# Transposed loads begun a batch earlier, weight loads moved to another queue, and maxima by matmul, in an attention plus mixture-of-experts kernel

## The edit

The transposed loads for the logits begin in the last batch, one per group, into seven buffers in place of four; the first two shared units read the first of these in place of loads of their own. The maxima over the partitions, of the shared weights and of the experts' weights, are found by a TensorE transpose, a VectorE reduction and a TensorE matmul with ones, in place of GpSimd's reductions. The expert weights are issued by ScalarE's queue, two matrices per unit in units 2 to 13 (before: by SyncE's, three per unit, one after the other); the searches for their maxima begin at unit 8 in place of 10. The scatters of the slot table no longer wait for these, and the table is read back before the stores of unit 29 in place of after those of unit 30. In the prologue, GpSimd does the first deviations and the reduction of the weights ahead of its masks, and VectorE and ScalarE take their steps in another order.

```diff
         xtl.append(xn[:].rearrange("p t c -> p (t c)").bitcast(F16).rearrange("p (c n) -> p c n", c=2 * CC))
+        xtl += [qkh, qkl, qkf[:].rearrange("p i t -> p (i t)").bitcast(F16).rearrange("p (c n) -> p c n", c=2 * CC)]
...
-        LOADS_AT, FIRST_AT, SCALE_AT, SECOND_AT = 2, 10, 19, 20
+        LOADS_AT, FIRST_AT, SCALE_AT, SECOND_AT = 2, 8, 17, 18
...
-        PREP_MAX, PREP_TOP, PREP_SCALE, PREP_SUM = (0, 4), (1, 0), (1, 1), (1, 1)
+        PREP_MAX, PREP_TOP, PREP_SPREAD, PREP_SCALE, PREP_SUM, PREP_TAKE = (0, 4), (1, 0), (1, 1), (1, 1), (1, 2), (1, 3)
...
+        def columns_of(q):
+
+            return (0, 16) if q == 0 else (6, 16) if q == NB - 1 else (1 + (q - 1) % 5, 16 * ((q - 1) // 5) + 16)
...
+                        if cur and not nxt and s == M_SP + 1:
+                            logit_columns(g)
                         if not cur:
-                            if prev and g == s == 0:
-                                for q in range(3):
+                            if prev and (g, s) == (0, M_SP + 1):
+                                for q in range(NG, 6):
                                     logit_columns(q)
                             k = drain_slot(b, g, s)
-                            if k % 2 == 1 and 3 <= (k + 3) // 2 < NB - 1:
-                                logit_columns((k + 3) // 2)
+                            if k % 2 == 1 and 6 <= (k + 7) // 2 < NB - 1:
+                                logit_columns((k + 7) // 2)
...
                     sp.wait_ge(S["stats_taken"], NB)
...
                 elif q == 2:
                     sp.wait_ge(S["xnT_in"], 2 * NB)
-                elif q > 2:
-                    sp.wait_ge(S["lg_in"], 2 * (q - 3) + 2)
+                elif q in (3, 4):
+                    for j in range(2):
+                        sp.wait_ge(qk_stored[j], 32 * NB)
+                elif q == 5:
+                    sp.wait_ge(S["qkl_done"], 4 * NB)
+                elif q > 5:
+                    sp.wait_ge(S["lg_in"], 2 * (q - 5) + 2)
                 for j in range(2):
                     sp.wait_ge(xhl_stored[j], 16 * (q + 1))
-                sp.dma_start_transpose(xtl[q % 3], xhl_d[4 * P * q:4 * P * (q + 1), :]).then_inc(xtl_loaded[q % 3], 16)
+                at, _ = columns_of(q)
+                sp.dma_start_transpose(xtl[at][:], xhl_d[4 * P * q:4 * P * (q + 1), :]).then_inc(xtl_loaded[at], 16)
...
             def columns(u):
-                if u >= 4:
+                if u >= 6:
                     sp.wait_ge(S["u_in"], 2 * (u - 4) + 2)
                 sp.dma_start_transpose(xts[:, u % 4], xhl_d[2 * P * u:2 * P * (u + 1), :]).then_inc(xts_loaded[u % 4], 16)
...
-            def load_matrix(e, k):
-                if 3 * e + k > 0:
-                    sp.wait_ge(S["w_exp"], 48 * e + 16 * k)
-                (off, n), src = MATS[k], (Wg, Wu, Wd)[k]
-                dst = wraw[:, e + 1, off // 2:off // 2 + n]
-                w = src[e].rearrange("(c p) n -> p c n", p=P)
-                sp.dma_start(dst.rearrange("p (c n) -> p c n", n=w.shape[2]), w).then_inc(S["w_exp"], 16)
-
-            columns(0)
-            sp.dma_start_transpose(xtl_end, xhl_d[NTOK - 4 * P:NTOK, :]).then_inc(xtl_loaded[3], 16)
-            for u in range(1, 4):
+            columns(2)
+            sp.dma_start_transpose(xtl_end, xhl_d[NTOK - 4 * P:NTOK, :]).then_inc(xtl_loaded[6], 16)
+            for u in range(3, 6):
                 columns(u)
             for n in range(ROWS_AHEAD):
                 residual_rows(n)
...
             for u in range(SH_UNITS):
-                if u == SH_UNITS - 1:
+                if u == SH_UNITS - 3:
+                    for k in range(3):
+                        sp.wait_ge(scattered[k], 32 * len(range(k, TILES, 3)))
+                    sp.dma_start(tok_rows[:].rearrange("p n o -> p (n o)"), tok_d.rearrange("(p n) o -> p (n o)", p=P)
+                                 ).then_inc(S["rows_in"], 16)
+                if u == SH_UNITS - 2:
                     for k in range(4):
                         gathered_columns(k)
-                if u == LOADS_AT:
-                    sp.wait_ge(S["lg_in"], TILES // 2)
-                if u + 4 < SH_UNITS:
+                if 2 <= u < SH_UNITS - 4:
                     columns(u + 4)
                 for n in (2 * u, 2 * u + 1):
                     store(n)
                     if n + ROWS_AHEAD < TILES:
                         residual_rows(n + ROWS_AHEAD)
-                for e, k in expert_parts(u, LOADS_AT, 3):
-                    load_matrix(e, k)
-                if u == SH_UNITS - 2:
-                    for k in range(3):
-                        sp.wait_ge(scattered[k], 32 * len(range(k, TILES, 3)))
-                    sp.dma_start(tok_rows[:].rearrange("p n o -> p (n o)"), tok_d.rearrange("(p n) o -> p (n o)", p=P)
-                                 ).then_inc(S["rows_in"], 16)
...
+            def input_rstd(n):
+
+                pool.wait_ge(S["var_done"], n + 1)
+                pool.sem_inc(S["pool_passed"], 1)
+                nc.gpsimd.tensor_tensor(rstd[:], mv[:, :, 1], neghalf[:], ALU.pow).then_inc(S["rstd_done"], 1)
+
+            pool.wait_ge(S["pool_const"], 2)
+            input_rstd(0)
+
+            pool.wait_ge(S["attn_w"], 1)
+            nc.gpsimd.partition_all_reduce(qk_top[:], qk_max[:], P, RMAX).then_inc(S["qk_topped"], 1)
+
             link.link(pool, nc.gpsimd.memset(mask[:], 0.0))
             link.link(pool, nc.gpsimd.memset(pick[:], 0.0))
...
-            def input_rstd(n):
-
-                pool.wait_ge(S["var_done"], n + 1)
-                pool.sem_inc(S["pool_passed"], 1)
-                nc.gpsimd.tensor_tensor(rstd[:], mv[:, :, 1], neghalf[:], ALU.pow).then_inc(S["rstd_done"], 1)
-
-            input_rstd(0)
-            pool.wait_ge(S["attn_w"], 1)
-            nc.gpsimd.partition_all_reduce(qk_top[:], qk_max[:], P, RMAX).then_inc(S["qk_topped"], 1)
...
-                        if not cur and prev and (g, s) == PREP_TOP:
-
-                            pool.wait_ge(S["gprep"], 1)
-                            nc.gpsimd.partition_all_reduce(top[:, 1:3, :], top[:, 1:3, :], P, RMAX
-                                                           ).then_inc(S["topped"], 1)
...
-            for t in range(BEFORE_MAX):
-                scatter(t)
-            pool.wait_ge(S["wmax_done"], 3 * E)
-            nc.gpsimd.partition_all_reduce(top[:, 0, 0:3], run3[:], P, RMAX).then_inc(S["topped"], 1)
-            for t in range(BEFORE_MAX, TILES):
+            for t in range(TILES):
                 scatter(t)
...
             def prologue():
-                act.wait_ge(S["pool_const"], 3)
                 for t in range(NT):
                     normalise(0, 0, t)
                 for c in range(2):
                     xn_high(0, c, XN_BANK[c])
-                act.wait_ge(S["scales_done"], 1)
-                for i in range(4):
+                act.wait_ge(S["scales_done"], 2)
+                for i in range(2):
                     first_high(i)
                 for t in range(NT):
                     normalise(1, 1, t)
+                for i in range(2, 4):
+                    first_high(i)
...
+            def load_matrices(n):
+
+                if n == 0:
+                    act.wait_ge(S["lg_in"], TILES // 2)
+                    act.wait_ge(S["u_in"], 4)
+                    act.wait_ge(S["lo_done"], 2 * NB)
+                    for stored in (*x1_stored, *xhl_stored):
+                        act.wait_ge(stored, 16 * NB)
+                else:
+                    act.wait_ge(S["w_exp"], 32 * n)
+                for m in (2 * n, 2 * n + 1):
+                    e, k = m // 3, m % 3
+                    (off, size), src = MATS[k], (Wg, Wu, Wd)[k]
+                    dst = wraw[:, e + 1, off // 2:off // 2 + size]
+                    w = src[e].rearrange("(c p) n -> p c n", p=P)
+                    nc.scalar.dma_start(dst.rearrange("p (c n) -> p c n", n=w.shape[2]), w).then_inc(S["w_exp"], 16)
...
+                if LOADS_AT <= u < LOADS_AT + 3 * E // 2:
+                    load_matrices(u - LOADS_AT)
...
                 variance(0)
-                input_shift(0)
-
...
                 link.link(dve, nc.vector.tensor_tensor(rope_t[:, 1], od, sinv, ALU.mult))
+                input_shift(0)
                 nc.vector.tensor_tensor(ev, ev, cosv, ALU.mult)
...
-                dve.wait_ge(S["biascols"], 1)
-                nc.vector.tensor_copy(bcol[:], ps_m[:, 0:4])
+                dve.wait_ge(S["attn_w"], 2)
                 link.link(dve, nc.vector.tensor_copy(wah[:], wa[:, 0:2, :]))
                 nc.vector.tensor_tensor(wal[:], wa[:, 0:2, :], wah[:].bitcast(F32),
                                         ALU.subtract).then_inc(S["scales_done"], 1)
+                dve.wait_ge(S["biascols"], 1)
+                nc.vector.tensor_copy(bcol[:], ps_m[:, 0:4]).then_inc(S["scales_done"], 1)
 
             def prologue_qkv():
```

(117 more changed lines are left out.)

## The computation

```python
# x: (16, 512, 256) float32; 16 heads; 8 experts, top 2; inner width 512
x = x + attention(layernorm(x))        # rotary by head index, causal softmax, output projection
xf = layernorm(x).reshape(8192, 256)
xn = layernorm(xf) * ln_scale + ln_bias
probs = softmax(xn @ gate_w.T)
p, idx = top_k(probs, 2);  p = p / (p.sum(-1) + 1e-5)
w = sum_k(p[:, k] * onehot(idx[:, k]))
swiglu = lambda z, g, u, d: (silu(z @ g) * (z @ u)) @ d
out = swiglu(xf, sWg, sWu, sWd)        # shared expert, every token
for e in range(8):
    out = out + w[:, e] * swiglu(xf, Wg[e], Wu[e], Wd[e])
x = x + out
```

## Where the time went without the edit

| stretch (us) | stage | PE busy, us | granted clock | DMA busy share |
|---|---|---|---|---|
| 0 to 50 | start | 14.55 | 1.00 | 0.23 |
| 50 to 100 | first batch | 32.44 | 0.76 | 0.32 |
| 700 to 720 | a steady batch | 19.81 | 1.00 | 0.32 |
| 720 to 740 | last batch | 16.30 | 1.00 | 0.35 |
| 740 to 760 | last batch | 14.82 | 0.91 | 0.08 |
| 760 to 800 | drain | 23.50 | 0.66 | 0.32 |
| 800 to 850 | drain, logits | 30.96 | 0.63 | 1.04 |
| 850 to 900 | shared units | 47.77 | 1.00 | 0.48 |
| 900 to 950 | shared units | 41.24 | 0.93 | 0.67 |
| 950 to 1000 | shared units | 44.15 | 0.93 | 0.65 |
| 1000 to 1050 | shared units | 46.77 | 1.00 | 0.42 |
| 1100 to 1698 | end of shared, routed | 570.93 | 0.99 | 0.53 |

### Its profile

How to read it: one execution, slowest core, us unless ns; L and a number is a source line. 1 busy time by engine, 2 the same in 40 slices (tenths; PEclk the granted TensorE clock), 3 DMA queues, 4 the chain that set the end, 5 groups by cost and what they waited for, 6 DMA issues and landing times.

```text
span 1698.1 us, 42367 instructions
## 1 busy us (share of the span) xinstructions
PE 1530.8 (90%) x14770; PEld 1112.7 (66%) x14771; DVE 1053.5 (62%) x1850; ACT 836.7 (49%) x1257; POOL 897.6 (53%) x1125
## 2 busy tenths in 40 slices
PE   2589999999999999975598799979999999999996
PEld 1345555555555555533486688868888888888885
DVE  5567888888888888874277677753333333333332
ACT  1266667676666766653132225534444444444442
POOL 1145555555555555542204537756666666666662
PEclk9799999999999999995699999989999999999999
DMA  2322333333333333324946744435555555556552
GB/s 62 112 89 88 113 108 105 109 112 104 114 111 101 113 113 101 101 70 90 210 134 185 211 100 104 101 91 93 104 99 102 97 105 98 99 102 98 104 82 35
DMA packets 285962, 181.29 MB, mean 107 GB/s; under 512 B 163313, under 2 KB 276465, under 8 KB 285810
## 3 DMA queue, kind: packets, MB, share of 16 engines
q1 hardware_dynamic: 255602, 143.50, 30.8%
q0 software_dynamic: 30208, 35.81, 13.3%
HBM read 84.04 MB, written 60.30 MB: 85 GB/s over the span
## 4 chain that ended last, share of the span: by engine, by line
PE 72%; DVE 9%; DMA 6%; issue 4%; SPq 3%; ACT 3%; POOL 2%; POOLq 0%; DVEq 0%; ACTq 0%
PE bank L1538 21%; PE pair_s L1800 14%; PE bank L1671 8%; PE pair_t L1800 7%; PE bank L1800 7%; PE pair_s L1598 5%; PE pair_t L1645 3%; PE bank L1706 3%; SPq L435 2%; ACT prob L879 2%; PE bank L1687 1%; PE pair_s L1618 1%; DVE top L1438 1%; DVE mx L1143 1%; POOL prob L678 1%
## 5 line engine op out<-in xcount | busy, mean ns | idle before, releaser
L879 ACT ACTIVATE prob<-pair_t 128x1024 f32<-128x1024 f32 x320 | 327.7, 1024 | 233.1 <-PE pair_t L1645 228.3
L678 POOL TENSOR_SCALAR_AFFINE_SELECT prob<-prob 128x256 f32<-128x256 f32 (+1 forms) x448 | 200.7, 462 | 327.1 <-ACT prob L879 324.5
L807 POOL DMA_INDIRECT out_x<-ysb,tok_rows x136 | 218.9, 1609 | 164.2 <-ACT ysb L997 117.5
L973 ACT CAST early<-early 128x512 f16<-128x512 f32 (+1 forms) x208 | 125.1, 602 | 327.4 <-DVE early L1464 327.4
L1464 DVE SCALAR_TENSOR_TENSOR early<-pair_s,h_s,sg 128x512 f32<-128x512 f32 (+1 forms) x104 | 75.8, 729 | 243.8 <-PE pair_s L1800 224.2
L1470 DVE TENSOR_TENSOR early<-early 128x512 f16<-128x512 f32 (+1 forms) x208 | 139.8, 672 | 140.1 <-ACT early L973 140.1
L1800 PE MATMUL pair_s<-xt,wbuf 128*128 128x256 f16 (+1 forms) x1728 | 195.4, 268 | 9.2 <-DMA xt<-xrow 9.2
L765 POOL DMA_INDIRECT tok_d<-tok_w,dest_i x128 | 136.9, 1070 | 110.4 <-DVE dest_i L1391 56.8
L1538 PE MATMUL bank<-wbuf,early 128*128 x1632 | 190.3, 273 | 4.7 <-issue 3.3
L1671 PE MATMUL bank<-prob,v_op 128*32 128x512 f32 (+3 forms) x2048 | 182.0, 451 | 5.4 <-POOL prob L678 5.1
L1800 PEld LDWEIGHTS pair_s<-xt,wbuf 128*128 x1728 | 164.1, 98 | 30.0 <-issue 9.8
(11 more groups left out here) (253 smaller groups left out, 2733.6 us busy)
## 6 DMA issues: line engine op xcount, KB each, us to landing
q_op<-qk_d SPq DMA_DIRECT2D x192, 64.0 KB, 2.4
k_op<-qk_d SPq DMA_DIRECT2D x192, 64.0 KB, 2.4
x_in<-in_L_attn_x SPq DMA_DIRECT2D x16, 512.0 KB, 4.0
qk_d<-qkh SPq DMA_DIRECT2D x32, 256.0 KB, 2.2
qk_d<-qkl SPq DMA_DIRECT2D x32, 256.0 KB, 2.4
xres<-in_L_attn_x SPq DMA_DIRECT2D x16, 512.0 KB, 4.5
x_d<-x SPq DMA_DIRECT2D x32, 256.0 KB, 2.1
xhl_d<-xhl SPq DMA_DIRECT2D x32, 256.0 KB, 2.5
```

The source lines that it names most:

```text
L678: last = nc.gpsimd.affine_select(out=v, in_=v, compare_op=ALU.is_ge, fill=0.0, base=0, pattern=[[0, v.shape[1]], [1, P]], channel_multipli ...
L807: pool.indirect_dma_start(out=out, out_offset=bass.IndirectOffsetOnAxis(ap=tok_rows[:, k, 0:1], axis=0), in_=ysb[:, k % ROWS_AHEAD], in_of ...
L879: nc.scalar.activation(prob[:, half, u].rearrange("p a n -> p (a n)"), pair_t[:].rearrange("p a n -> p (a n)"), ACT.Exp, scale=exp_by).the ...
```

## On the chip

Run time went down by 2.2%.

The kernel after took 1662.84 us (median of 8 runs, 1660.61 to 1665.92), the kernel before 1700.63 us beside it (1694.52 to 1705.05): a ratio of 0.9778, with a 95% interval of 0.9761 to 0.9796, or 37.8 us less by the medians.

A forecast was written before the change was run, and what follows sets the result against it. TensorE was taken to set the pace in steady batches and units, the change acting only where it waits. Terms of 9, 16, 10, 8 and 2 us sum to 45 of 1701, put a little higher: 1654 us, range 1632 to 1680.

The forecast's parts named there:

- Start: Prologue: bias matmuls leave the path, rotation no longer waits behind GpSimd's masks, second batch's deviation starts earlier; 9 us.
- Drain: Last batch to first shared unit: shift rows sooner, no wait for last store, six logits' loads done ahead; 16 us net.
- two losses against it: In the drain: a transposed load between the last batch's operand loads, and late first residual rows; counted within 16 us net.
- Shared units: Weights leave SyncE's queue, which held the units' columns some 35 us; searches still limit eight units by VectorE; 10 us.
- Slot table: End of the shared units: the table, read at 1123.93, comes before the last unit is done; 8 us.
- Clock: A steadier granted clock gives 2 us; the sum was put a little higher for the clock.
- The way to the other side: ScalarE's waits for weight pairs and last-batch transposed loads' issue cancel the gain; about 1708 us; slower had chance 0.06.

## Review

### Why the prediction was right, and which term was off

The kernel became faster by 37.8 us (1700.63 to 1662.84), inside the range of 1632 to 1680 us; 1654 was forecast, from five terms that sum to 45 us, put a little higher. The main cause is that TensorE waits less at the three joints between the stages, as one trace of each kernel shows: 16.9 us less from the last batch's store of queries and keys through the drain to the first shared unit, 9.2 us less before the first routed unit, and 8.5 us less in the prologue. TensorE's own busy time is the same (1530.8 and 1530.9 us). The forecast had these three joints, with 16, 8 and 9 us, and was right in the places and near in the sizes; that they agree within 1.2 us is partly chance, since such a stretch differs by 2 us between profiles of kernels that are alike in it. The term that failed is the one for the shared units: 10 us expected, 1.4 us found (10.6 us between the first shared and the first routed unit, less the 9.2 us of waiting at the end). It took the gain from the weights' new place too high, and put at nothing a wait for GpSimd that the change itself brings into the second unit and that took 5.7 us back.

**Start, 9 us expected, 8.5 us found.** The forecast said that the bias matmuls no longer stand ahead of the weights' split, that the rotation of the weights no longer waits for GpSimd's masks, and that the second batch's deviation comes earlier. All three left the path, and the first projection starts 8.8 us sooner (28.89 us in place of 37.65). It rests on the traces alone; no run took the parts of the prologue apart. A new limit has come up behind it: the input load for the third batch was issued at 58.21 us, behind the queries' and keys' loads and six loads for later stages, and VectorE (3.69 us) and then TensorE (4.85 us) waited for it.

**Drain, 16 us expected, 16.9 us found.** The forecast said that the shift rows and the gate's weights come sooner, that the first shared unit no longer waits for the last store and a load of its own, and that six of the logits' transposed loads are done ahead, with two losses against it. Most of the gain lies behind the gate's weights, with which the logits begin: from there to the first unit it took 51.4 us before and 36.8 after. What is left there is paced by transposed loads: nine of 512 KB took 26.5 us from the first issue to the last landing (793.65 to 820.18 us). With four done ahead in place of six the first unit started 5.4 us later and the kernel took 6.8 us more (by the ratios, 0.9818 against 0.9778). With the first two units on loads of their own it started 6.0 us later and the kernel took 7.5 us more (0.9822). The loss that the forecast put against it, a transposed load between the last batch's operand loads, is real: with all six issued at the head of the drain, where the DMA engines had been nearly idle, the first unit started 4.6 us sooner, and the time went down to a ratio of 0.9743, with an interval that touches the other one. So the buffers and the first units' new operand brought the gain, and the start in the last batch took some of it away. The other loss that was put against it, residual rows that come late, didn't show: VectorE waited for none at its first result at 836.32 us. What the maxima by TensorE bring wasn't tried alone; the gate's weights were ready 63.4 us behind the last batch's store before, 61.1 us after, and 56.4 us with the six loads moved into the drain.

The Trainium skill, "DMA: Bandwidth & Descriptors", section "Latency and other measured facts", gives 261 GB/s for a DMA transpose whose middle dimension isn't contiguous, and about 350 to 400 GB/s for a contiguous one. These nine loads got 178 GB/s (9 times 524,288 bytes in 26.5 us), with the last stores of the batch among them; the measurement decides here.

**Shared units, 10 us expected, 1.4 us found.** The forecast said that the weights leave SyncE's queue, where they had held up the units' columns, and that the searches still make VectorE the limit for eight units. Both are so. By the starts of VectorE's results, with 1 for the first unit:

| part of the shared stage | before, us | after, us | difference |
|---|---|---|---|
| first matmul to result 1 | 14.9 | 15.4 | +0.6 |
| result 1 to 2 | 8.8 | 14.5 | +5.7 |
| result 2 to 8, the sort | 57.9 | 57.8 | -0.1 |
| the eight units with searches | 84.7 | 77.5 | -7.2 |
| the others, without the wait at the end | 118.0 | 117.6 | -0.4 |

First, the end of the weights' wait was worth 7.2 us. Four units had lain 46 us apart in all, where 31.4 us is TensorE's pace, but their searches ran under that wait; now all eight units go at 9.69 us in place of 7.86, which costs 14.6 us where before the last four alone had cost 7.3. Second, the variances of all the tokens are now taken behind the first unit's steps, so GpSimd's power on them (10.56 us) ends late, and VectorE waited 5.11 us for it before the sort. The forecast has no term for this. With the sort one unit later the wait was gone and the stage was 2.7 us shorter, with ratios whose intervals overlap (0.9753 and 0.9778); the rest of the 5.7 us is by the traces alone. No run put the weights back on SyncE's queue. The new queue didn't set the pace of the searching units: those in which the third search followed right on a landing weight load and those in which it didn't are both 9.69 us apart.

**Slot table, 8 us expected, 9.2 us found.** The forecast said that the table, read after the last stores before, is read before the last unit is done. TensorE's wait before the first routed unit, 9.17 us, is gone. Two waits ended together there before: the scatters had stood for 21.9 us behind the searches, so that the last went out at 1121.14 us, and the read stood behind the stores of the last unit but one, which were issued at 1121.99. With the read alone at its old place the wait was 8.07 us and the kernel took 9.7 us more than after; with the scatters alone held behind the searches it was 10.01 us and 12.2 us more. So taking away only one of the two would have brought hardly anything.

**Clock, 2 us expected, 1.7 us found** between the first routed unit and the end. The first 24 matmuls there took 4.37 us behind the wait and 2.78 us without one; the runs in which the wait came back had the slow ones again (4.77 and 5.05 us). Over the whole kernel the clock gave nothing that shows: the first 24 matmuls of the shared units took 5.28 us in place of 4.30, and TensorE's busy time is the same.

**The way to the other side** that the forecast named had two parts. ScalarE held up by waiting for each pair of weights didn't come: from the second result to the eighth the distances are those of the kernel before. The issue of the transposed loads in the last batch did come, at the 4.6 us above.

What stays open is whether the batches themselves lose a little: from the second batch to the last they took 618.8 us in the one profile of before, and 619.8 to 624.1 us in seven of kernels with the new prologue.

### What to carry to other kernels

Ask of a stage that waits for loads how many of them are still to come when it starts, and give them buffers; then issue them where the DMA engines and the queue are idle, not merely as early as a buffer is free. When a stall is to go, list every wait that ends within a few microseconds of it: here two ended together, and either alone brought the stall back. When a wait is taken off a stage, count again the work that ran under it, since that is the next limit. And when a step is moved, ask which engine takes its result and when: four short steps that went behind the first unit here made a 10.56 us step late.

### What the runs showed of the hardware that was not expected

Issuing a transposed load of 512 KB held SyncE's queue for 1.9 to 2.4 us as a rule and for 3 to 4 us at times, against about 0.43 us for one of the plain loads beside it. The four in the last batch held it for 9.3 us, while the DMA engines were about half busy (0.54 from 735 to 755 us). Whether the 4.6 us that they cost came by the queue, by the DMA engines or by the lower clock wasn't taken apart.

GpSimd's power on a 128x64 tile took 10.56 us, and on a 128x4 tile 1.05 us (1.60 us the first time): the time grows with the columns, and at 64 of them it is longer than a whole shared unit of 7.86 us.
